# Cross attention of a fused transformer block: dealing the projections and context tiles to other steps, and the product with V between the turned scores of two steps

## The edit

The fills are dealt anew. Before, step 6 had no fill, and step 15 had a tile but no projection. Now step 6 has no fill, step 14 has a tile but no projection, and the last projection of V stands in step 15. In steps 6 and 14 (`PV_EARLY`) the product with V moves from the end of the step to the place between the first and the second pair of turned scores, and step 14's tile follows it there. Two tiles stand in step 10 on either side of the product with V, one each after the sums of steps 11 and 15, and one (`c3`) at the end of step 13. The bank in which the last group's row maxima are turned changes to suit. ScalarE evicts the projection of the steps 5 and 13 behind that step's last exponentials instead of ahead of them.

```diff
-                [("k", 3, 0)], [("v", 1)], [("k", 3, 1)], [("v", 2), ("c", 0)], [("v", 3), ("c", 1)], [("v", 4), ("c", 2)],
-                [("v", 5), ("c", 3), ("c", 4)], [("c", 5)]]
+                [("k", 3, 0)], [("v", 1)], [("k", 3, 1), ("c", 0), ("c", 1)], [("v", 2), ("c", 2)], [("v", 3)], [("v", 4), ("c", 3)],
+                [("c", 4)], [("v", 5), ("c", 5)]]
+
+        PV_EARLY, TILE_EARLY = (6, 14), (("c", 0), ("c", 4))
...
-        TURN_BANK = (0, 1, 1, 0)
+        TURN_BANK = (0, 1, 1, 1)
...
+            def product_v(b, g):
+                pv(b, g)
+                if whole(b, g * HPG):
+                    whole_sums(g)
+
             def body(b, att, nxt, prv):
                 a = b.plus(1)
                 for h in range(NH):
                     for o, l in late(b, h, att, prv):
                         score_t(o, l, 0)
+                    for o, g in late_group(b, h, att, prv) if h in PV_EARLY else ():
+                        product_v(o, g)
+                    for f, o in fill_at(b, h, "c") if h in PV_EARLY else ():
+                        fill_(o, f)
                     for f, o in fill_at(b, h, "kv"):
                         fill_(o, f, (0,))
...
-                    for f, o in fill_at(b, h, "c") if h == NH - 1 else ():
-                        fill_(o, f)
...
-                    for o, g in late_group(b, h, att, prv):
-                        pv(o, g)
-                        if whole(o, g * HPG):
-                            whole_sums(g)
+                    for f, o in fill_at(b, h, "c") if h not in PV_EARLY else ():
+                        if f in TILE_EARLY:
+                            fill_(o, f)
+                    for o, g in late_group(b, h, att, prv) if h not in PV_EARLY else ():
+                        product_v(o, g)
                     for o, g in late_group(b, h - 1, att, prv):
                         if not whole(o, g * HPG):
                             sums(o, g)
-                    for f, o in fill_at(b, h, "c") if h < NH - 1 else ():
-                        fill_(o, f)
+                    for f, o in fill_at(b, h, "c") if h not in PV_EARLY else ():
+                        if f not in TILE_EARLY:
+                            fill_(o, f)
...
# VectorE
+                        for f, o in fill_at(b, h, "c") if u == 0 and h in PV_EARLY else ():
+                            low(o, f)
...
-                    for f, o in fill_at(b, h, "c"):
+                    for f, o in fill_at(b, h, "c") if h not in PV_EARLY else ():
                         low(o, f)
...
# ScalarE
-                        for f, o in fill_at(b, h, "kv" if h < NH - 1 else "c") if c == 2 else ():
+                        for f, o in fill_at(b, h, "kv") if c == 2 and h + 1 not in PV_EARLY else ():
+                            high(o, f)
+                        for f, o in fill_at(b, h, "c") if c == 1 and h in PV_EARLY else ():
                             high(o, f)
                         for o, l in late(b, h, att, prv):
                             exps(o, l, c)
-                    for f, o in fill_at(b, h, "c") if h < NH - 1 else ():
+                    for f, o in fill_at(b, h, "kv") if h + 1 in PV_EARLY else ():
+                        high(o, f)
+                    for f, o in fill_at(b, h, "c") if h not in PV_EARLY else ():
                         high(o, f)
```

More of the change, by code:

```diff
@@ L1195, in turns_before @@
             step = [h for h in range(NH) if fill in FILL[h]][0]
-            return (step + 1) // HPG if fill[0] == "c" and step < NH - 1 else step // HPG
+            return (step + 1) // HPG if fill[0] == "c" else step // HPG
         def turn_bank_free(b, g):
             step = HPG * g + HPG - 1
-            return latest(b, TURN_BANK[g], sum(len(FILL[h]) for h in range(step)) + len([f for f in FILL[step] if f[0] != "c" or step == NH - 1]))
+            return latest(b, TURN_BANK[g], sum(len(FILL[h]) for h in range(step)) + len([f for f in FILL[step] if f[0] != "c"]))
         def place(b, fill):
```

## The program it belongs to

```python
q_c = _ln(x) @ W_qc + b_qc
kv_c = _ln(context) @ W_kvc + b_kvc
k_c, v_c = jnp.split(kv_c, 2, axis=-1)
# heads are split off: B=16, NH=16, hd=32, N=224, S=750
c_attn_w = jax.nn.softmax(jnp.einsum('bhqd,bhsd->bhqs', q_c, k_c) * scale, axis=-1)
c_attn_out = jnp.einsum('bhqs,bhsd->bhqd', c_attn_w, v_c)
```

## Baseline

| | |
|---|---|
| median of three runs | 2734.68 us (2734.64 to 2736.46) |
| the profiled execution: its own time, its span | 2742.2 us, 2740.1 us |
| mean granted TensorE clock (share of full speed) | 0.978 |
| TensorE matmul busy | 2641.8 us, 96% |
| VectorE / GpSimd / ScalarE busy | 1718.8 us (63%) / 1296.6 us (47%) / 1133.7 us (41%) |

### One profiled run, no edit

How to read it: one execution, slowest core, us unless ns; L and a number is a source line. 1 busy time by engine, 2 the same in 40 slices (tenths; PEclk the granted TensorE clock), 3 DMA queues, 4 the chain that set the end, 5 groups by cost and what they waited for, 6 DMA issues and landing times. The chain is left out here.

```text
span 2740.1 us, 50012 instructions
## 1 busy us (share of the span) xinstructions
PE 2641.8 (96%) x18612; PEld 2155.5 (79%) x18612; DVE 1718.8 (63%) x3477; ACT 1133.7 (41%) x2187; POOL 1296.6 (47%) x1447
## 2 busy tenths in 40 slices
PE   8999999999879999999999999999889999999997
PEld 6688888888668888888888888887568888888886
DVE  6677777777727777677776777666654444444431
ACT  4345444444434555555555555554532112122110
POOL 1444445454414777777677777777710220220211
PEclk9999999999789999999999999999899999999999
DMA  8454444545343444444444444433331111111110
GB/s 222 130 129 117 125 127 122 133 109 144 100 125 95 111 109 108 113 114 114 110 108 118 117 109 107 116 94 97 109 113 35 43 47 36 43 47 35 43 43 23
DMA packets 170769, 269.86 MB, mean 98 GB/s; under 512 B 30849, under 2 KB 84609, under 8 KB 170513
## 3 DMA queue, kind: packets, MB, share of 16 engines
q1 hardware_dynamic: 167456, 259.33, 35.3%
q0 software_dynamic: 3072, 7.34, 0.8%
HBM read 111.11 MB, written 36.77 MB: 54 GB/s over the span
## 5 line engine op out<-in xcount | busy, mean ns | idle before, releaser
L1630 ACT ACTIVATE cross_prT<-cross_tr_ps 125x448 f32<-125x448 f32 x768 | 405.9, 544 | 298.8 <-PE cross_tr_ps L1391 289.8
L1510 DVE TENSOR_REDUCE cross_parts<-cross_sc_ps 112x1 f32<-112x500 f32 x512 | 337.6, 664 | 244.2 <-PE cross_sc_ps L1377 243.0
L1677 POOL TENSOR_TENSOR cross_part<-cross_prT 125x448 f32<-125x448 f32 x252 | 291.1, 1155 | 219.3 <-PE cross_or_ps L1411 130.8
L1017 POOL TENSOR_TENSOR self_psum<-self_prT 112x224 f32<-112x224 f32 x256 | 173.3, 677 | 352.4 <-ACT self_prT L907 343.1
L1391 PE MATMUL cross_tr_ps<-cross_qst,cross_kst 98*125 98x224 f32 x1536 | 313.3, 289 | 10.6 <-ACT cross_prT L1630 6.5
L1391 PEld LDWEIGHTS cross_tr_ps<-cross_qst,cross_kst 98*125 98x125 f32 x1536 | 254.3, 189 | 79.9 <-ACT cross_prT L1630 33.8
L1679 POOL TENSOR_TENSOR cross_part<-cross_part,cross_prT 125x448 f32<-125x448 f32 x252 | 292.6, 1161 | 19.8
L2074 ACT ACTIVATE mlp_hv<-mlp_h_ps,mlp_b 128x512 f32<-128x512 f32 x112 | 76.9, 687 | 520.1 <-PE mlp_h_ps L73 506.1
L1377 PE MATMUL cross_sc_ps<-cross_kst,cross_qst 96*112 96x500 f32 (+1 forms) x1024 | 266.0, 339 | 5.0 <-DVE cross_parts L1510 3.1
L1991 DVE CAST mlp_hT_h<-mlp_hv 128x512 fp32r<-128x512 f32 x112 | 53.0, 473 | 320.8 <-ACT mlp_hv L2074 320.8
L907 ACT ACTIVATE self_prT<-self_st_ps 112x448 f32<-112x448 f32 x256 | 138.9, 543 | 212.8 <-PE self_st_ps L487 211.5
(11 more groups left out here) (275 smaller groups left out, 6766.7 us busy)
## 6 DMA issues: line engine op xcount, KB each, us to landing
cross_kst<-cross_nat_h SPq DMA_DIRECT2D x512, 93.8 KB, 2.2
cross_c_in<-in_context SPq DMA_DIRECT2D x96, 250.0 KB
cross_kst<-cross_nat_l SPq DMA_DIRECT2D x256, 93.8 KB, 2.2
cross_qst<-qc SPq DMA_DIRECT2D x192, 112.0 KB, 2.5
self_kst<-self_nat_h SPq DMA_DIRECT2D x128, 112.0 KB, 2.3
self_qst<-self_natq_h SPq DMA_DIRECT2D x128, 112.0 KB, 3.3
self_x_in<-in_x SPq DMA_DIRECT2D x16, 448.0 KB, 3.7
self_kst<-self_nat_l SPq DMA_DIRECT2D x64, 112.0 KB, 2.3
```

The source lines that it names most:

```text
L1017: pool.tensor_tensor(psum[:, j], prT[:, j, 0], prT[:, j, 1], ALU.add).then_inc(p_summed, 1)
L1510: dve.tensor_reduce(parts[:, g % 2, j, u, 0:1], sc_ps[u][0:QN, 0:SHALF[0]], AX_X, ALU.max, negate=True).then_inc(maxed, 1)
L1630: act.activation(prT[:, slot(h), 2 * c:2 * c + 2], bank(h, c)[0:SN, 0:2 * N].rearrange("p (k t) -> p k t", k=2), ACT.Exp).then_inc(exped, 1)
L1677: pool.tensor_tensor(part[:], prT[:, j, 0:2], prT[:, j, 2:4], ALU.add).then_inc(pre_summed, 1)
```

## Measured

Change in run time: -0.47%.

The changed kernel took 2722.31 us (median of 4 runs, 2719.26 to 2726.52) against 2734.93 us beside it: a ratio of 0.9953, 95% interval 0.9939 to 0.9966, or 12.6 us less.

The account below looks back on a forecast made before the run. The prediction took TensorE to set the time, so only its gaps count. Its terms of 5.4, 8.4 and 1.5 us sum to 15 us, 2734.7 - 15 = 2719; it forecast 2718 us, between 2709 and 2730.

Parts of the forecast that it names:

- only the gaps on TensorE count: Where the change acts, TensorE's instructions run almost without a gap and no matmul is added or dropped; work moves into gaps.
- the sum of about 15 us: Whole kernel: 5.4 us at step 6, 8.4 us around step 15 and 1.5 us for tiles beside column tiles.
- Step 6: Turned and last scores: gaps of 0.60 us a batch close, 0.26 us returns as a wait; net 0.34 us, 5.4 us in all.
- the product needs the normalization: Step 6: the early product with V waits for the previous group's normalization, about 0.26 us behind the turned scores.
- Around step 15: Last tile's 0.29 us bank wait goes, about as much added for drains: 0.6 us times 14 batches, 8.4 us.
- drains between tiles: Between the tiles of steps 14 and 15: an estimated saving about as large as the 0.29 us at the last tile.
- Tiles beside column tiles: Putting tiles beside column tiles by itself saves some 0.1 us a batch, 1.5 us in all.
- The rival, waits of 1.5 us ahead of the early products: Both early-product steps: waits for normalization or exponentials hold up TensorE, losing 48 us, time 2768 us; chance of slower 0.05.

## Looking back

### Why the prediction was right, and which of its steps were not

The main cause: TensorE sets the time of the cross attention, and in a step without a projection it stood waiting for ScalarE's exponentials, for VectorE's row maxima and for a PSUM bank. The 2.4 us product with V, put between the turned scores of that step, gives the other engines time to catch up. With the fills dealt anew but the product left at the end of its steps (step 14's tile and ScalarE's evictions of the projections of steps 5 and 13 go back with it), the kernel took 2745.77 us, 6.7 us more than the kernel before beside it (ratio 1.0027, 1.0016 to 1.0037); with both it took 12.6 us less than before (0.9953, 0.9939 to 0.9966). At full clock a batch took 72.63 us before, 73.11 us with the dealing alone and 71.51 us with both, so the early product, with the tile and the evictions that go with it, is worth 1.60 us a batch under the new dealing: 0.37 us in steps 6 and 7 and 1.24 us in steps 14 and 15.

- **That only the gaps on TensorE count, and the sum of about 15 us** (right, the sum in part by luck). Instruction counts are equal. The foreseen terms come to some 1.04 us a batch, and the batch fell by 1.12 us, 14.6 us over the 13 batches at full clock. But 0.20 us of this came from step 2, which had no term, and the steps with a term gave 0.92 us.
- **Step 6: 0.60 us of gaps closed, 0.26 us given back to a wait for the previous normalization, net 0.34 us** (net right by luck, both terms too small). Before, the second pair of turned scores came 0.59 us behind the first, where 0.21 us is undisturbed, and the product came 0.94 us behind the last scores (1423.33 - 1422.39), where 0.55 us is: 0.38 + 0.39 = 0.77 us, and all of it was won. Counting only what stuck out beyond a row's own length had undersized the gaps. The wait is 0.40 us idle, in every batch. The normalization does end 0.26 us behind the turned scores, as priced, but the product starts only some 0.15 us behind that end. Steps 6 and 7 fell from 9.01 to 8.64 us: 0.77 - 0.40 = 0.37 us. Put alone into the kernel before, the early product of step 6 took 6.6 us off (0.9980, 0.9971 to 0.9990).
- **That the product needs the normalization** (right). With the normalization ahead of the row maximum the batch fell by another 0.25 us, and the kernel took 2719.01 us (0.9929, 0.9914 to 0.9943, against 0.9953, 0.9939 to 0.9966; the intervals overlap, but nearly every batch is faster by 0.3 us). The product then started 0.48 us behind the turned scores instead of 0.77, and still 0.146 to 0.147 us behind the end of the normalization, as without that edit. The normalization could not come earlier still, since it needs the reciprocal, 1.55 us on VectorE.
- **Around step 15: 0.6 us, half because a projection stands there and tiles have free banks, half for drains between tiles** (size about right, the reason only in part). Steps 11 to 0 won 0.55 us a batch. The wait of the last tile for its bank did go with the dealing, and it was worth more than its 0.29 us idle: the tile came 0.69 us behind scores that are followed after some 0.23 us where nothing waits, so about 0.46 us went. No run shows the half put down to drains: before and after, each batch has eight groups of matmuls in column tiles, and whatever comes behind one starts 0.28 us after the group's last matmul. And the forecast had no term for what the dealing does by itself, which is to move the bare step from 15 to 14. Without the product between its turned scores step 14's third turned scores wait 1.09 us for ScalarE, which evicts a tile and normalizes a context tile first, and steps 14 and 15 cost 1.24 us more than with it. A part of the gain is lost again in step 15, whose first turned scores come 0.60 instead of 0.46 us behind the scores; that the eviction of step 14's tile delays the exponentials there is read from the order of the work and was not tried.
- **Tiles beside column tiles: 0.1 us a batch** (about right). With one tile less beside a product and one more alone, the batch took 71.60 us: by rows 0.06 us goes with this one tile (0.36 us beside the product, 0.42 us alone). The other tiles were not moved one by one.
- **Missed altogether: 0.20 us of step 2.** Before, in 8 of the 13 batches step 2 took 3.51 to 4.17 us instead of 3.41. In one of them the row shows why: the turned scores came before their row maxima had been placed by DMA:

```profile
1186.02 0.48 PE L1391 MATMUL cross_tr_ps<-cross_qst,cross_kst 98*125 98x224 f32 x2 [0.51 <-DMA cross_qst<-cross_mrow_l]
```

  Here TensorE stood 0.51 us; step 2 took 3.61 us on average before and 3.41 in every batch after. The last tile now stands behind the turning of the maxima of step 15 and no longer ahead of it, so that 8.71 us (1453.43 to 1462.14) instead of 8.31 us (1395.68 to 1403.99) lie between that turning and step 2. Step 2 stayed at 3.58 us where only the product of step 6 was moved, and fell to 3.41 us where only the fills were dealt anew, which agrees. But the slack of 0.4 us is not a guarantee: with the normalization moved forward in the changed kernel, one batch of 13 took 4.03 us there. That the slack alone does it was not tried by itself.
- **The rival, waits of 1.5 us ahead of the early products** (did not come). Step 6 waits 0.40 us, step 14 not at all: its product starts 1445.71 - 1445.33 = 0.38 us behind the first turned scores.

On what a tile's place can be worth, the Trainium skill's page "TensorEngine Tiling (Array Packing)", section Key Properties, says that a change of tiling mode drains TensorE. The trace of the change agrees with a small cost on the way in: the product in 32-column tiles starts 1394.14 - 1393.59 = 0.55 us behind the last scores, turned scores start 0.46 us behind them, 0.09 us less. As there are eight such groups in a batch before and after, saved drains are not where the 0.55 us of steps 11 to 0 came from.

### What to carry to other kernels

When the engine that sets the time has one step with too little work between two uses of the same buffers, look for work that already stands in that step and put it between them; dealing work to other steps alone only moves the bare step, here at a loss. Before moving an instruction forward, list everything it waits for with the time each ends, on every engine, and what each of these waits for in turn: the normalization, put ahead of a row maximum of over 0.5 us, came only 0.30 us earlier, because it needs the reciprocal before it. When pricing a gap, compare the distance between starts with an undisturbed one; the idle time that a profile shows is only the part beyond the row's length (0.29 us of about 0.46 at the last tile). Compare one period in a stretch where both traces have the same granted clock; two whole profiled spans can differ by more than the change is worth.

### What was not expected of the hardware

The reciprocal of a 128x224 tile takes VectorE 1.55 us, where the multiplication of the same tile with it takes 0.37 us; it sits on the way to the normalization and so on that of the early product: with the row maximum out of the way, the normalization still started only 0.13 us behind the reciprocal's end. The granted clock averaged 0.93 and 0.95 in the two profiles over the same 380 us of untouched code, ahead of the change; the first product with V came 860.16 - 856.41 = 3.75 us earlier for it or for other reasons outside the change, and no run here tells what set the clock.
